# Expert stage of an eight-core layer: one-block unit first, weight pieces issued singly, down blocks in pairs, row transpositions moved

## The chip, the cores and the metric

One Trainium2 chip, eight cores, all running the same program on an eighth of the tokens each (2048 rows of 1024), with no exchange between them. The metric is the device time of the slowest core in microseconds. TensorE does matrix multiplications, ScalarE (ACT) activations and copies, VectorE (DVE) elementwise work, GpSimd (POOL) elementwise work and the software-built DMAs, and SyncE (SP) issues other DMAs.

## The reference, cut to what matters

```
xx = pad(x)[:, :-1]
xk, xv, xr = (x * mix + xx * (1 - mix) for mix in (time_mix_k, time_mix_v, time_mix_r))
kv = (xk @ Wk.T) * (xv @ Wv.T);  r = xr @ Wr.T
state = kv_t + decay * state;    o_t = r_t * (time_first * kv_t + state)
x = layernorm(x + (norm(o) * ln_g + ln_b) @ Wo.T)

scores = sigmoid(x @ gate_w.T)             # 8 experts, the best 2 of each row
sel = top_k(scores + bias, 2);   w_t = score of the row for a chosen expert, else 0
for e in range(8):
    h = square(relu((x * w_t) @ w_up[e].T))      # 1024 -> 2048
    out += h @ w_down[e].T                       # 2048 -> 1024
x = layernorm(x + out)
```

A row whose expert was not chosen contributes nothing, so the kernel computes only the 4096 (row, expert) pairs of each core. How many fall to each expert depends on the data: about 512, for no expert over 547.

## The kernel before

The first part (the projections, the recurrence, the output projection, the first layer norm, the gate and the ranking of rows by expert) ends at about 540 us and is not touched but for one table. The last part (both results of each row gathered and added, second layer norm) begins when the last down block is done, at about 1290 us. The change lies in the expert stage between them.

**Blocks, units, groups.** The pairs are sorted by expert into 40 blocks of 128 rows. Blocks form units that share one expert's weights: 4 units of four blocks, 8 of two, 8 of one. Units form 8 groups of five blocks (`GROUPS`, a unit is (width, number)): groups 0 to 3 are a four and a one, groups 4 to 7 are two twos and a one. `MEMBERS[g]` lists a group's units in their order. VectorE builds the assignment at run time (L723 to L845): an expert with over 384 rows takes a four (experts 0 to 3) or two twos (experts 4 to 7), and an expert with over 512 rows takes the one-block unit (1, e) besides. A unit that nobody takes is idle. It is computed all the same, on whatever weights lie in its set, and its output is read by nobody.

**Weights.** An expert's weights are four quarters (two of up, two of down) of two pieces each; a piece is 128 x 4096, read as f32 (2.10 MB) and written as bf16 (1.05 MB). SBUF holds two sets of four quarters; group g uses set g % 2. In `LOADED` VectorE notes for each unit, in the order in which the set's units run, the expert that it uses (an idle unit is given the one that its set held before, L823 to L828). Where a unit's expert is the one that the set holds already, the row numbers in `WIDX` are moved outside the table (`OUTSIDE`, L837): the indirect DMA of `load` (L1154) is issued, moves nothing, and still raises its semaphore. `first_load` (L1146) fetches expert 0 into set 0 and expert 1 into set 1 by plain DMAs.

**What sets the order.** All of it is written out by hand, engine by engine. POOL issues each load when TensorE has freed the quarter: an up quarter when the set's previous unit has done that half of its up work (`p_up`), a down quarter when that unit's last block has done that half (`p_dn`). POOL's transfers run in one queue. In group g POOL gathers the rows of group g + 1 (`gather`), then issues the up quarters of the group's later units and of the first unit of group g + 2, and then the down quarters of the same units.

**TensorE.** `up_unit` multiplies a unit's rows by its up quarters in pieces (hidden chunk by chunk, 512 columns of PSUM); ACT applies relu, DVE squares into `HT`. `down_block` makes 16 matmuls for each half of the output of one block, and DVE casts the two halves (L929). `rows_t` transposes a block of the next group's rows (8 matmuls); ACT copies it to `XTT` (L1093), and the next transposition waits for that copy, since both use the same bank. In a group all ups come first, then all downs with one `rows_t` behind each block.

## Time and profile before

| | us |
|---|---|
| median of 3 runs | 1378.41 (1374.5 to 1389.07) |
| the profiled execution | 1369.59 |
| its span on the slowest core (core 1) | 1368.0 |
| spans of cores 0 to 7 | 1360.6, 1368.0, 1365.6, 1359.2, 1360.9, 1348.5, 1359.1, 1340.0 |
| granted TensorE clock, mean by core | 0.845 to 0.858 |

A profile page gives busy times of the engines over the span, and lines of the kernel with their mean duration and the idle time of the engine just before them, with what ended that idle time. A timeline row has its start, the busy time of a run of equal instructions, the engine, the line, the operation with its operands, the count, and in brackets the idle time before it. The operands are named W (the weight sets and all that shares their memory), F (the other large buffer), U (PSUM). Some matmul records are missing from the trace, so a count may be 31 for 32.

### The profile page before, as it was taken

To read this page: it belongs to the slowest core of one execution; us is meant where nothing else is said; L and a number is where in the kernel's file an instruction comes from. 1 tells how busy PE (TensorE), PEld (TensorE's weight loads), DVE (VectorE), ACT (ScalarE), POOL (GpSimd) and SP (SyncE) were. 2 spreads that over 40 slices of the span, in tenths; PEclk is the share of its full clock that TensorE was granted. 3 is DMA by queue.
4 is the path that set the end of the run, shared out by engine and by line. 5 is a ranking of instruction groups with operands and counts; after the bars stand their busy time and mean duration, and the time that the engine had idled before them with its cause. 6 is when DMAs were issued, how large, how long until landed. Compare 5 with 4: busy or idle time off the path is not lost.

```text
span 1368.0 us, 17059 instructions; the slowest of 8 cores (1340.0 to 1368.0 us)
## 1 busy us (share of the span) xinstructions
PE 965.2 (71%) x6037; PEld 550.9 (40%) x6037; DVE 521.1 (38%) x1163; ACT 305.7 (22%) x468; POOL 349.0 (26%) x313
## 2 busy tenths in 40 slices
PE   0453968789689662818999998985686785999600
PEld 0121424445445361305454543554345544667200
DVE  4196966849656435101121213111121111112177
ACT  0000215252152330201121212121112111222056
POOL 3013130401300202502422213141231222211284
PEclk9986989988799755768999999997898988999955
DMA  9911011121011911896767788664735627000477
GB/s 246 197 54 56 14 62 59 39 104 32 16 47 39 174 50 39 152 174 110 141 132 138 148 155 166 110 128 90 139 68 117 122 55 148 11 30 9 144 240 261
DMA packets 46482, 144.25 MB, mean 105 GB/s; under 512 B 19904, under 2 KB 20032, under 8 KB 37056
## 3 DMA queue, kind: packets, MB, share of 16 engines
q0 software_dynamic: 32720, 96.67, 38.1%
q1 hardware_dynamic: 13680, 46.49, 9.8%
q8 instruction: 50, 0.82, 0.2%
q14 instruction: 32, 0.26, 0.1%
HBM read 428.43 MB, written 23.07 MB: 330 GB/s over the span
## 4 chain that ended last, share of the span: by engine, by line
PE 53%; DMA 17%; issue 14%; DVE 9%; ACT 3%; POOL 2%; another core or an unknown queue 2%; DVEq 0%; ACTq 0%; POOLq 0%; SPq 0%
PE U L425 17%; PE U L410 17%; DMA W<-wx,WIDX 13%; PE U L228 9%; PE U L334 4%; DMA W<-wk 3%; PE U L248 2%; DVE W L473 2%; POOL W L1168 2%; PE U L238 1%; PE U L387 1%; ACT W L1047 1%; DVE W L482 1%; DVE W L514 1%
## 5 line engine op out<-in xcount | busy, mean ns | idle before, releaser
L410 PE MATMUL U<-F,W 128*128 128x128 bf16 (+2 forms) x2560 | 307.5, 284 | 99.3 <-DMA W<-wx,WIDX 84.1
L425 PE MATMUL U<-W,F 128*128 128x512 bf16 x1280 | 286.6, 382 | 32.8 <-DMA W<-wx,WIDX 32.7
L1168 POOL DMA_INDIRECT W<-wx,WIDX x160 | 159.2, 995 | 533.6 <-PE U L410 261.7
L410 PEld LDWEIGHTS U<-F,W 128*128 128x128 bf16 x2560 | 217.2, 102 | 188.7 <-issue 132.1
L228 PE MATMUL U<-F,W 128*128 128x512 bf16 x896 | 214.2, 401 | 66.4 <-DMA W<-wk 41.0
L922 DVE TENSOR_TENSOR F<-F 128x512 bf16<-128x512 bf16 x160 | 68.0, 426 | 340.2 <-ACT F L1086 332.9
L425 PEld LDWEIGHTS U<-W,F 128*128 128x128 bf16 x1280 | 123.6, 98 | 181.1 <-issue 42.9
L228 PEld LDWEIGHTS U<-F,W 128*128 128x128 bf16 x896 | 91.3, 102 | 180.5 <-issue 94.8
L1086 ACT ACTIVATE F<-U 128x512 bf16<-128x512 f32 x160 | 94.8, 597 | 307.7 <-PE U L410 272.2
L929 DVE CAST F<-U 128x1024 bf16<-128x1024 f32 x40 | 49.0, 1224 | 278.6 <-PE U L425 247.8
L1134 POOL TENSOR_TENSOR W<-F 128x512 f32<-128x512 f32 x40 | 52.1, 1306 | 260.3 <-DVE F L450 178.9
L450 DVE SCALAR_TENSOR_TENSOR F<-W,CONST,F 128x512 bf16<-128x512 f32 x112 | 104.4, 944 | 12.7 <-POOL W L1134 12.7
L1093 ACT ACTIVATE F<-U 128x1024 bf16<-128x1024 bf16 x40 | 41.0, 1024 | 299.8 <-PE U L387 258.6
L334 PE MATMUL U<-W 128*128 128x512 bf16 x256 | 65.4, 423 | 0.0
L1006 ACT ACTIVATE W<-U 128x512 f32<-128x512 f32 x40 | 23.4, 593 | 180.3 <-PE U L228 180.3
L1181 POOL DMA_INDIRECT F<-x,IDX x40 | 39.1, 978 | 87.7 <-DVE IDX L845 77.1
L467 DVE TENSOR_TENSOR W<-U,W 128x512 f32<-128x512 f32 x40 | 27.4, 685 | 61.2 <-PE U L228 55.6
L1240 POOL DMA_INDIRECT W<-y,PI x32 | 44.0, 1376 | 21.2 <-DMA y<-F 12.9
L473 DVE TENSOR_TENSOR_SCAN W<-DEC,STATE,W 128x512 f32<-128x512 f32 x32 | 47.2, 1474 | 1.4 <-DVE W L467 1.4
L248 PE MATMUL U<-CONST,W 128*128 128x8 f32 x256 | 38.6, 287 | 12.6 <-ACT W L1021 8.2
L1142 POOL TENSOR_TENSOR W<-W,F 128x1024 f32<-128x1024 f32 x16 | 42.2, 2662 | 15.4 <-DMA W<-xr 15.4
L248 PEld LDWEIGHTS U<-CONST,W 128*128 128x128 f32 x256 | 39.3, 239 | 15.2 <-issue 14.2
(186 smaller groups left out, 601.1 us busy)
## 6 DMA issues: line engine op xcount, KB each, us to landing
W<-wx POOLq DMA_DIRECT2D x16, 1024.0 KB
F<-xt SPq DMA_DIRECT2D x5, 2052.0 KB, 10.5
y<-F SPq DMA_DIRECT2D x40, 256.0 KB
W<-xr SPq DMA_DIRECT2D x16, 512.0 KB, 3.5
out<-W SPq DMA_DIRECT2D x16, 512.0 KB
W<-wo SPq DMA_DIRECT2D x1, 4096.0 KB, 31.7
x<-W SPq DMA_DIRECT2D x16, 256.0 KB, 2.0
F<-x POOLq DMA_DIRECT2D x1, 4096.0 KB, 16.3
```

The costliest lines, as they stand in the source:

```text
L228: ins = T_.matmul(P[bank], w[:, kc, mc * 128:(mc + 1) * 128], x[:, kc, :], start=(kc == 0), stop=(kc == KC - 1))
L248: ins = T_.matmul(P[7][:, j * 8:(j + 1) * 8], GT[:, k, :], c("gate", k * 8, k * 8 + 8), start=(k == 0), stop=(k == KC - 1))
L334: ins = T_.matmul(P[2 + 2 * (j % 2) + n], O[:, kc, j * 128:(j + 1) * 128], WOT[:, kc, n * 512:(n + 1) * 512], start=(kc == 0), stop=(kc == ...
L410: ins = T_.matmul(P[q % 3][:, i * cols:(i + 1) * cols], w[:, k, (hb % 8) * 128:(hb % 8 + 1) * 128], XTT[g % 2][:, k, off:off + cols], star ...
L425: ins = T_.matmul(P[4 + 2 * (blk % 2) + half], HT[:, k, off:off + 128], w[:, k, :], start=(k == 0), stop=(k == HC - 1))
L450: V.scalar_tensor_tensor(dst[t % 2][:, kc, :], D[kc % 2], c(tm, kc, kc + 1), XT[:, kc, 0:TT], ALU.mult, ALU.add).then_inc(*up(name, t, kc))
L473: V.tensor_tensor_scan(A[i], view(DEC, mc, [0, TT]), KV[i], STATE[:, mc:mc + 1] if t > 0 else 0.0, ALU.mult, ALU.add).then_inc(*up("v_scan ...
L922: V.tensor_tensor(HT[:, piece * each:(piece + 1) * each, off:off + cols], rows, rows, ALU.mult).then_inc(*up("v_h", q))
L929: V.tensor_copy(YB[blk % 3], U[2 + blk % 2][:, :]).then_inc(*up("v_yb", blk))
L1086: S.activation(RE[q % 2], P[q % 3], AF.Relu).then_inc(*up("a_relu", q))
L1134: G.tensor_tensor(D[kc % 2], XT[:, kc, 1:TT + 1], XT[:, kc, 0:TT], ALU.subtract).then_inc(*up("g_d", t, kc))
L1168: G.indirect_dma_start(SLOT[q][:, k * 4096:(k + 1) * 4096], None, wx_d, bass.IndirectOffsetOnAxis(WIDX[:, col:col + 1], 0), bounds_check=l ...
```

## The change

1. In every group the one-block unit comes first: `[(1, g), (4, g)]` and `[(1, g), (2, ..), (2, ..)]`. The table that is written from PSUM into `LOADED` is permuted to match.
2. `load` and `first_load` issue one piece, not two; `held` issues both. POOL's order in group g is now: the up quarters of the later units, and behind each of them one piece of the down quarters of group g + 1's first unit; then the down quarters of the later units, and behind each one piece of the up quarters of group g + 2's first unit; then the row gather of group g + 2. Of set 1's first load only the two up quarters stand ahead of group 0; the other four pieces stand between the loads of group 0.
3. Down runs two blocks side by side: half 0 of both, then half 1 of both (`down_half`, `down_unit`).
4. The row transpositions stand in two bunches: two behind the up work of the group's first unit (`EARLY = 2`), three behind its down work; ACT's copies likewise.

```diff
-GROUPS = [[(4, g), (1, g)] for g in range(4)] + [[(2, 2 * g - 8), (2, 2 * g - 7), (1, g)] for g in range(4, 8)]
+GROUPS = [[(1, g), (4, g)] for g in range(4)] + [[(1, g), (2, 2 * g - 8), (2, 2 * g - 7)] for g in range(4, 8)]
+EARLY = 2
...
+            def down_unit(n):
+                eng.wait_ge(*at("v_h", PFIRST[n + 1] - 1))
+                pair = min(2, WIDTH[n])
+                for b in range(FIRST[n], FIRST[n + 1], pair):
+                    for half in range(2):
+                        for blk in range(b, b + pair):
+                            down_half(n, blk, half)
...
                     up_unit(n)
+                    if n == MEMBERS[g][0] and g + 1 < NGRP:
+                        for b in range(EARLY):
+                            rows_t(GBLK * (g + 1) + b)
                 for n in MEMBERS[g]:
-                    for b in range(WIDTH[n]):
-                        down_block(n, b)
-                        if g + 1 < NGRP:
-                            rows_t(FIRST[n] + b + GBLK)
+                    down_unit(n)
+                    if n == MEMBERS[g][0] and g + 1 < NGRP:
+                        for b in range(EARLY, GBLK):
+                            rows_t(GBLK * (g + 1) + b)
...
-            V.tensor_copy(view(LOADED, NOW, [HALF, 2], [2, 2]), view(U[3], 16, [4, 2], [8, 2])
+            V.tensor_copy(view(LOADED, NOW + 1, [HALF, 2], [2, 2]), view(U[3], 16, [4, 2], [8, 2])
...
+            def held(n, quarter):
+
+                load(n, quarter, 0)
+                load(n, quarter, 1)
...
-            for quarter in range(4):
-                first_load(1, quarter)
-            load(MEMBERS[0][0], 3)
+            held(MEMBERS[0][0], 3)
+            for quarter in range(2):
+                first_load(1, quarter, 0)
+                first_load(1, quarter, 1)
             for g in range(NGRP):
-                if 0 < g < NGRP - 1:
-                    gather(g + 1)
-                for parts in ((0, 1), (2, 3)):
-                    for n in MEMBERS[g][1:] + (MEMBERS[g + 2][:1] if g + 2 < NGRP else []) \
-                            + (MEMBERS[1][:1] if g == 0 else []):
-                        for quarter in parts:
-                            load(n, quarter)
+                parts = [(quarter, part) for quarter in (2, 3) for part in range(2)]
+                for n in MEMBERS[g][1:]:
+                    for quarter in (0, 1):
+                        held(n, quarter)
+                        if g + 1 < NGRP:
+                            quarter, part = parts.pop(0)
+                            load(MEMBERS[g + 1][0], quarter, part) if g > 0 else first_load(1, quarter, part)
+                if g + 1 < NGRP:
+                    for quarter, part in parts:
+                        load(MEMBERS[g + 1][0], quarter, part) if g > 0 else first_load(1, quarter, part)
+                parts = [(quarter, part) for quarter in (0, 1) for part in range(2)]
...
+                for n in MEMBERS[g][1:]:
+                    for quarter in (2, 3):
+                        held(n, quarter)
+                        if g + 2 < NGRP:
+                            quarter, part = parts.pop(0)
+                            load(MEMBERS[g + 2][0], quarter, part)
+                if g + 2 < NGRP:
+                    for quarter, part in parts:
+                        load(MEMBERS[g + 2][0], quarter, part)
+                    gather(g + 2)
```

TensorE, group 7, up work, in the program before. U0 and U1 hold the up results, and the width of a row tells the unit: 128x256 a two, 128x128 the one.

```order
L410 MATMUL U1<-F8,W8 128x256 x16
L410 MATMUL U0<-F8,W8 128x128 x64
L410 MATMUL U1<-F8,W8 128x128 x32
L410 MATMUL U0<-F8,W8 128x128 x32
L425 MATMUL U3<-W8,F8 128x512 x32
```

The same engine from the down work of group 4 to that of group 5 in the changed program (L388 transposes rows, L411 is up, L422 down).

```order
L422 MATMUL U2<-W8,F8 128x512 x32
L388 MATMUL U1<-CONSTB,F8 128x128 x24
L422 MATMUL U3<-W8,F8 128x512 x16
L422 MATMUL U2<-W8,F8 128x512 x16
...
L411 MATMUL U0<-F8,W8 128x128 x32
L411 MATMUL U1<-F8,W8 128x128 x32
L411 MATMUL U0<-F8,W8 128x128 x64
L388 MATMUL U1<-CONSTB,F8 128x128 x16
L411 MATMUL U1<-F8,W8 128x256 x16
L411 MATMUL U0<-F8,W8 128x256 x32
```

The one-block unit has moved from behind the twos to the group's head, in up and in down, two transpositions stand together behind its up and three behind its down, and the wide down work alternates between the two blocks' banks in runs of 16.

POOL, group 4 in the program before, from the row gather on: two rows for each quarter, up quarters of the second two, of the one, and of group 6's first unit, then (waiting for `p_dn`) the down quarters.

```order
L1181 DMA F<-x,IDX 128x1024 [waits p_xt] x5
L1168 DMA W<-wx,WIDX 128x4096 [waits p_up]
L1168 DMA W<-wx,WIDX 128x4096
L1168 DMA W<-wx,WIDX 128x4096 [waits p_up]
L1168 DMA W<-wx,WIDX 128x4096
```

POOL, group 4 in the changed program, between the row gathers of groups 5 and 6 (the `p_dn` rows up to the first x3 are single pieces of group 5's down quarters).

```order
L1195 DMA F<-x,IDX 128x1024 [waits p_xt] x5
L1177 DMA W<-wx,WIDX 128x4096 [waits p_up] x2
L1177 DMA W<-wx,WIDX 128x4096 [waits p_dn]
L1177 DMA W<-wx,WIDX 128x4096 [waits p_up] x2
L1177 DMA W<-wx,WIDX 128x4096 [waits p_dn]
L1177 DMA W<-wx,WIDX 128x4096 [waits p_up] x2
L1177 DMA W<-wx,WIDX 128x4096 [waits p_dn]
L1177 DMA W<-wx,WIDX 128x4096 [waits p_up] x2
L1177 DMA W<-wx,WIDX 128x4096 [waits p_dn] x3
```

Where up to eight pieces of the other groups' first units stood together, one stands now behind each pair of a later unit's pieces; the row gather has gone from the head of the group's list to its end.

## Rows read from the trace of the kernel before

**Rows 1.** The page: span; busy time of TensorE; costly lines; the software queue.
```profile
span 1368.0 us, 17059 instructions; the slowest of 8 cores (1340.0 to 1368.0 us)
PE 965.2 (71%) x6037; PEld 550.9 (40%) x6037; DVE 521.1 (38%) x1163; ACT 305.7 (22%) x468; POOL 349.0 (26%) x313
...
q0 software_dynamic: 32720, 96.67, 38.1%
...
L410 PE MATMUL U<-F,W 128*128 128x128 bf16 (+2 forms) x2560 | 307.5, 284 | 99.3 <-DMA W<-wx,WIDX 84.1
L425 PE MATMUL U<-W,F 128*128 128x512 bf16 x1280 | 286.6, 382 | 32.8 <-DMA W<-wx,WIDX 32.7
...
L929 DVE CAST F<-U 128x1024 bf16<-128x1024 f32 x40 | 49.0, 1224 | 278.6 <-PE U L425 247.8
```

**Rows 2.** Core 6, lines 410 and 425: what ended TensorE's idle time (us, times).
```profile
  DMA W<-wx,WIDX: 94.6, 11
...
  DMA W<-wx,WIDX: 29.1, 14
```

**Rows 3.** Spans and granted clock of the cores.
```profile
core 1: 1368.0 us, clock 0.853
...
core 6: 1359.1 us, clock 0.853
```

**Rows 4.** Core 6, timeline of TensorE, groups 0 and 1 (start, busy, idle before).
```profile
548.81 28.74 PE L410 MATMUL U<-F,W 128*128 128x512 bf16 x125 [0.22 <-issue]
619.87 8.71 PE L410 MATMUL U<-F,W 128*128 128x128 bf16 x128 [42.31 <-DMA W<-wx,WIDX]
628.63 6.85 PE L425 MATMUL U<-W,F 128*128 128x512 bf16 x31
635.32 0.61 PE L387 MATMUL U<-CONSTB,F 128*128 128x128 bf16 x8
635.77 7.07 PE L425 MATMUL U<-W,F 128*128 128x512 bf16 x31
...
666.59 27.57 PE L410 MATMUL U<-F,W 128*128 128x512 bf16 x125
```

**Rows 5.** Core 6, timeline of TensorE, groups 4, 5 and 7.
```profile
937.15 19.22 PE L410 MATMUL U<-F,W 128*128 128x256 bf16 x192 [14.80 <-DMA W<-wx,WIDX]
...
985.60 9.96 PE L425 MATMUL U<-W,F 128*128 128x512 bf16 x31 [8.05 <-DMA W<-wx,WIDX]
...
1025.18 7.07 PE L410 MATMUL U<-F,W 128*128 128x256 bf16 x48 [3.08 <-ACT F L1086]
...
1208.75 31.68 PE L410 MATMUL U<-F,W 128*128 128x256 bf16 x320
1241.16 3.73 PE L410 MATMUL U<-F,W 128*128 128x128 bf16 x64 [0.72 <-DMA W<-wx,WIDX]
...
1274.35 7.08 PE L425 MATMUL U<-W,F 128*128 128x512 bf16 x31 [0.83 <-DMA W<-wx,WIDX]
```

**Rows 6.** Core 1, stretches: length, busy by engine, clock, DMA share, GB/s written.
```profile
590.00:600.00 10.00, 0.00 (x0) 0.00 (x0) 0.00 (x0) 0.00 (x0) 0.00 (x0) 0.58 1.01 173
600.00:610.00 10.00, 0.00 (x0) 0.00 (x0) 0.00 (x0) 0.00 (x0) 0.00 (x0) 0.50 1.04 174
...
1230.00:1240.00 10.00, 10.00 (x94) 8.96 (x92) 2.24 (x7) 3.58 (x6) 2.09 (x3) 1.00 0.02 2
...
1290.00:1300.00 10.00, 0.65 (x3) 0.10 (x1) 1.22 (x1) 0.00 (x0) 0.14 (x1) 0.73 1.01 383
```

**Rows 7.** Core 6, timeline of POOL: the first load behind half of unit (1, 0).
```profile
625.77 0.99 POOL L1168 DMA_INDIRECT W<-wx,WIDX  x1 [45.16 <-PE U L410]
627.06 0.99 POOL L1168 DMA_INDIRECT W<-wx,WIDX  x1 [0.30 <-issue]
```

**Rows 8.** Core 6, timeline of TensorE: row transpositions back to back.
```profile
540.74 1.01 PE L387 MATMUL U<-CONSTB,F 128*128 128x128 bf16 x8 [1.26 <-ACT F L1093]
```

More of the change, by code:

```diff
@@ L1102, in _ @@
                         relu(q)
+                    if n == MEMBERS[g][0] and g + 1 < NGRP:
+                        for b in range(EARLY):
+                            rows_t(GBLK * (g + 1) + b)
                 if g + 1 < NGRP:
-                    for b in range(GBLK):
+                    for b in range(EARLY, GBLK):
                         rows_t(GBLK * (g + 1) + b)
@@ L1144, in _, with first_load, load @@
             last_row = G.to_reg(NE * 8 * 128 - 1)
-            def first_load(s, quarter):
+            def first_load(s, quarter, part):
                 q = 4 * s + quarter
-                for k in range(2):
-                    row = 1024 * s + 256 * quarter + 128 * k
-                    G.dma_start(SLOT[q][:, k * 4096:(k + 1) * 4096], wx_d[row:row + 128, :]
-                                ).then_inc(wsem[q], 16)
-            def load(n, quarter):
+                row = 1024 * s + 256 * quarter + 128 * part
+                G.dma_start(SLOT[q][:, part * 4096:(part + 1) * 4096], wx_d[row:row + 128, :]
+                            ).then_inc(wsem[q], 16)
+            def load(n, quarter, part):
                 g = OFGROUP[n]
```

57 lines of the change are left out of this document (31 added, 26 removed).

## The prediction

> **What bounds the kernel now.** I read the page first: TensorE is busy for 965 us of the span of 1368, and the two lines of the expert stage, L410 (up) and L425 (down), make 594 of them and wait 84.1 + 32.7 = 117 us for weight transfers [rows 1]. The same two sums on core 6 are 94.6 and 29.1 us [rows 2]. So the stage is a TensorE stage with about 120 us of weight waits in it, and it is the same on every core; core 1 is the slowest, core 6 is 9 us shorter [rows 3].
>
> Where the waits are: on core 6 one of 42.31 us behind the first four-block unit [rows 4], and in groups 4 to 6 waits of 8 to 15 us twice a group (14.80 and 8.05 in group 4) [rows 5]. None of them is for weights that are really fetched. Unit (2, 1) needs the same expert as (2, 0); its loads name rows outside the table and move nothing. But their semaphores come up behind the real pieces that POOL queued earlier (two quarters of group 5 and five row gathers). Queue order is the cause. In the last group, where nothing is prefetched, the queue is idle (DMA share 0.02 [rows 6]) and the same empty loads cost 0.72 us [rows 5]. That each expert is fetched once is in the queue's bytes: 8 experts of 8.39 MB, 6.3 for three projections, 10.5 and 8.4 for the two kinds of row gathers, 4.2 for the residual and 0.1 make the 96.67 MB [rows 1].
>
> A real piece is 1.05 MB written. With the queue full the core writes 173 to 174 GB/s [rows 6], so a piece takes 6.05 us and a quarter (two pieces) 12.1.
>
> **What the change does, part by part.**
>
> *Order of the units.* The one-block unit (1, g) now runs first and is the one whose weights are prefetched; the four-block or two-block units follow and are expected to hold. Here the data decides. A one-block unit belongs to expert g only if that expert has over 512 rows on this core (the table gives each expert one four and a one for the fifth block). Otherwise the unit is idle, and the table's scan gives an idle unit the expert that its set held before, that of group g - 2. Its prefetch is then empty, and the fetch of expert g moves to the next unit, inside the group, where it can be issued only as (1, g) frees its quarters. The reference's first layer on the given inputs gives these rows per expert on core 6: 531, 527, 502, 512, 497, 519, 499, 509. Experts 2, 3, 4, 6, 7 have no one-block unit (experts 0 and 1 are in place from the start whatever happens). So core 6 has **five late loads**. The others: core 0 {3, 6}, core 1 {5, 6, 7}, cores 2 and 3 {2, 5, 6}, core 4 {3, 6, 7}, core 5 {2, 6, 7}, core 7 {2, 6}. Before, the unit in front was never idle, so no core had any.
>
> *A group with its weights there.* The single pieces between the empty loads put at most one real piece (6 us) ahead of any empty one. An empty load lands 4.4 us after its trigger: the last two-block unit of group 7 ends at 1208.75 + 28.0 = 1236.75 and what waits for its release runs at 1241.16 [rows 5]. Each empty load thus lands 10 to 12 us after its trigger, and TensorE has 13 us or more of work (4.4 left of the one, 2.2 of transpositions and half an up unit of 13.8 or 7) before it needs it: no wait. Lengths: up of a four 27.6 and of a one 8.8 [rows 4], of two twos and a one 28.0 + 7.4 [rows 5]; down 6.9 per block and 0.45 per row transposition (628.63 to 635.32 to 635.77 [rows 4]).
>
> *Row transpositions.* They stood singly between down blocks, where the copy by ACT was hidden. Now two stand together and three together. Transpositions back to back wait 1.26 us each for ACT [rows 8], so three such waits, 3.9 us, are added per group. A group is then 27.6 + 8.8 + 5 x 6.9 + 5 x 0.45 + 3.9 = 77.1 us (fours) or 76.1 (twos), and the last 69.9.
>
> *Down side by side.* The same matmuls in another order with the same banks: no time. The cast of the first block of a pair has 3.5 us before its bank is wanted, and took 1.22 [rows 1]. With that cover gone it would be 1.2 us per pair, 16 in all.
>
> *Start.* Set 1's first load is eight pieces that stood ahead of the first empty load; core 6 waited until 619.87 [rows 4]. Now four of them do: 619.87 - 4 x 6.05 = 595.7. But the four-block unit now stands behind that wait (before, it ran ahead of it). 595.7 + 2 (cold clock) + 27.6 = 625.3 for the first down, against 628.63, and + 38.5 of down = 663.8 for group 1, against 666.59. The start gives 3 us only.
>
> *Without late loads*, core 6 would be: three groups of 77.1, three of 76.1, one of 69.9, and 5.6 in group 5, where TensorE waits for VectorE's table work (3.08 before [rows 5]) and now meets it earlier: 535.2. TensorE would end at 1199 where it ended at 1274.35 + 7.08 = 1281.4 [rows 5]: a gain of 82 on this core, 79 where group 3 also meets such work.
>
> *A late load.* Times from the group's start. The trigger for quarter 0 is half of (1, g), 4.4; POOL starts 1.4 us after such a trigger (625.77 for 624.3 [rows 7]). With the empty load's 4.4 and the quarter's 12.1, less about half a us of overlap, it lands 16 us after its trigger, at 20.4. TensorE is ready at 8.8 + 2.2 = 11.0: wait 9.4. Quarter 1 lands 12.1 behind it, at 32.5, or at 38.5 if the piece between is real (next group live). It is wanted after 1.8 of slow clock and half an up unit, at 36.0 (four) or 29.2 (two): wait 0 or 2.5 in a four, 3.3 or 9.3 in a two. Quarter 2 is freed 3.45 into down and lands at 19.4; TensorE is ready at 6.9 + 3 x 0.45 + 2 x 1.3 = 10.8: wait 8.6. Quarter 3 lands 12.1 and one output write (0.26 MB, 1.5 us) later, at 33.0, or 39.0 if the group after the next is live; it is wanted at 28.1: 4.9 or 10.9. After each wait of 8 us and more the clock is at its lower level: 9.96 us for a down block after 8.05 idle and 19.22 against 17.7 [rows 5]; I take 1.8. Core 6:
> group 2: 9.4 + 0 + 8.6 + 4.9 + 2 x 1.8 = 26.5;
> group 3: 9.4 + 0 + 8.6 + 10.9 + 5.4 = 34.3;
> group 4: 9.4 + 9.3 + 8.6 + 4.9 + 5.4 = 37.6;
> groups 6 and 7: 9.4 + 3.3 + 8.6 + 4.9 + 3.6 = 29.8 each. Sum 158.
>
> **Sum.** 663.8 + 535.2 + 158 = 1357.0 for TensorE's end, 75.6 later than 1281.4. The tail hangs on it: core 6 takes 1359.1 + 75.6 = 1434.7, and with 1.6 outside the span (1369.59 - 1368.0) 1436. The profiled execution lies 8.8 us under the median of the runs shown; I add half of that: 1440. Bounds of the price: the most that a stretch moves is 383 GB/s [rows 6], there without a cast, and a quarter reads 4.19 MB, so it takes 10.9 us at least; at most it takes 12.1 and has the five row gathers (1.31 MB, 7.5 us) in front.
> The same terms on the other cores: 0: 1355, 1: 1379, 2: 1398, 3: 1391, 4: 1378, 5: 1366, 7: 1335.
>
> The row for the rate is 174 GB/s written, 348 read, on 8 cores at once. The Trainium skill, page "DMA: Bandwidth & Descriptors", section Bandwidth, says that its rates hold for one core of a pair, and that two which stream together get about half of some 716 GB/s each. By that rule a late quarter, read while the neighbour is quiet, would go at up to 425 GB/s of reading, 9.9 us, and the sum would be some 45 us lower. No row here shows a core that loads weights alone.
>
> **Rivals.**
> - *Core 6's expert 3 is live.* It stands at 512 rows and 513 are wanted; a near tie that falls otherwise in bf16 moves it. Then 34.3 goes and group 2 gets 2.5: 1408. Nothing in the profile decides it.
> - *Late quarters are faster*, since the cores no longer load in step. For: 383 GB/s once [rows 6]. Against: that stretch casts nothing. At 10.9 us for a quarter each of the four legs is 1.2 shorter, and the piece between by 0.6: 5 to 6 us per late load, 1412. The rule of the page named above is this case.
> - *Late quarters queue behind row gathers.* A gather of five stands at the end of each group's list; if it is still running when quarter 0 is issued, up to 6 us more each: 1470. Against: it is issued early in the down work in groups 2 and 3.
> - *Faster: the change does what it says.* If the one-block units were live, or their prefetch real, core 1 is the slowest at 1368 - 79 and the time 1291. It decides by the count of late loads on the slowest core: 79/31.6 = 2.5. Cores 0 and 7, with two, must come out slightly shorter; core 6 with five cannot, unless the table works otherwise than I read it.
> - *Late loads wait at quarters 0 and 2 only*, 18 us each: 1440 - 158 + 90 = 1372. Against: quarter 3 follows quarter 2 by 12.1 and one pair of half blocks covers 6.9.
>
> **How the numbers follow.** Chances: five late loads as priced 0.57; expert 3 live 0.15; faster quarters 0.12; gathers in front 0.08; as it says 0.05; two waits only 0.03. The predicted time is the likeliest, 1440. The range takes the first four with their spread, 1402 to 1470. Over 1% is what a measurement can tell: faster 0.05, within 1% 0.03, slower 0.92.
>
> **What the profile afterwards would show.** In core 6, TensorE waits of about 9 us behind the one-block unit in up and in down, in groups 2, 3, 4, 6, 7 and none in 1 and 5; real weight traffic in the last group, where DMA was idle; waits for weights of some 170 us instead of 124. Spans that differ over the cores by the count of late loads, core 6 the longest by 30 us or more. The chain ends through weight loads. Three waits of 1.3 us for ACT per group. It is wrong if the cores stay within 2% of each other, or if core 0 or 7 is as long as core 6.

## The result and the profile after

The changed kernel takes 1449.05 us (median of 4 runs, 1441.17 to 1535.49), the kernel before beside it 1377.88 (4 runs, 1374.5 to 1389.07). The ratio is 1.048, with a 95% interval of 1.039 to 1.058: slower by about 5%. The forecast was 1440, range 1402 to 1470. The profiled execution took 1444.34. In some executions of these kernels the cores of one die show a lower granted clock and take some per cent longer; where that is so, the numbers of single cores below are those of the other die, called undisturbed.

The cores' spans and clocks after, against 1340.0 to 1368.0 before:

```profile
core 0: 1371.1 us, clock 0.851
core 1: 1406.9 us, clock 0.840
core 2: 1421.0 us, clock 0.836
core 3: 1431.8 us, clock 0.833
core 4: 1401.4 us, clock 0.845
core 5: 1403.2 us, clock 0.842
core 6: 1442.7 us, clock 0.833
core 7: 1370.8 us, clock 0.848
```

They are no longer alike: core 6, with five late loads, is 72 us longer than cores 0 and 7, with two each. (A late load: the one-block unit in front is idle, its prefetch moves nothing, and the expert's weights are fetched inside the group.) The page of the slowest core, in the lines that answer to [rows 1]:

```profile
span 1442.7 us, 17066 instructions; the slowest of 8 cores (1370.8 to 1442.7 us)
...
PE 969.1 (67%) x5964; PEld 555.7 (39%) x6037; DVE 521.1 (36%) x1163; ACT 305.5 (21%) x468; POOL 348.1 (24%) x313
...
L411 PE MATMUL U<-F,W 128*128 128x128 bf16 (+2 forms) x2548 | 300.7, 282 | 86.1 <-DMA W<-wx,WIDX 85.7
L422 PE MATMUL U<-W,F 128*128 128x512 bf16 x1248 | 295.3, 397 | 72.0 <-DMA W<-wx,WIDX 70.2
```

The work is the same. The waits for weights on core 6 are 85.7 + 70.2 = 155.9 us (forecast some 170) where they were 94.6 + 29.1 = 123.7 [rows 2], 32 more. The core grew by 84. Most of the rest stands with the row transpositions: the row of their line on core 6, before and then after.

```profile
L387 PE MATMUL U<-CONSTB,F 128*128 128x128 bf16 x320 | 26.4, 230 | 11.6 <-DMA F<-x,IDX 6.6 <-ACT F L1093 5.1
```

```profile
L388 PE MATMUL U<-CONSTB,F 128*128 128x128 bf16 x320 | 28.1, 239 | 58.7 <-ACT F L1101 42.2 <-DMA F<-x,IDX 16.5
```

Their waits for ACT went from 5.1 to 42.2 and those for gathered rows from 6.6 to 16.5: 47 us more. Down is busy 9 longer (295.3 against 286.6 before on this core), at a slower clock behind the waits. 32 + 47 + 9 less the 6.5 that the up line of before had waited for ACT is 82.

Core 6, timeline of TensorE (start, busy, line, operands, idle before). First group 1, which has no late load, then group 2, which has one:

```profile
597.62 29.56 PE L411 MATMUL U<-F,W 128*128 128x512 bf16 x125 [27.51 <-DMA W<-wx,WIDX]
...
665.74 7.31 PE L411 MATMUL U<-F,W 128*128 128x128 bf16 x128
...
674.86 0.61 PE L388 MATMUL U<-CONSTB,F 128*128 128x128 bf16 x8 [1.36 <-ACT F L1101]
675.52 27.57 PE L411 MATMUL U<-F,W 128*128 128x512 bf16 x125
...
743.45 7.31 PE L411 MATMUL U<-F,W 128*128 128x128 bf16 x128
...
752.57 0.61 PE L388 MATMUL U<-CONSTB,F 128*128 128x128 bf16 x8 [1.36 <-ACT F L1101]
765.93 29.04 PE L411 MATMUL U<-F,W 128*128 128x512 bf16 x125 [12.75 <-DMA W<-wx,WIDX]
794.81 7.07 PE L422 MATMUL U<-W,F 128*128 128x512 bf16 x31
...
815.73 9.20 PE L422 MATMUL U<-W,F 128*128 128x512 bf16 x31 [9.55 <-DMA W<-wx,WIDX]
829.03 22.57 PE L422 MATMUL U<-W,F 128*128 128x512 bf16 x94 [4.10 <-DMA W<-wx,WIDX]
```

Both groups start with the one-block unit (7.31 us) and two transpositions. In group 1 the four-block unit follows at once; in group 2 TensorE stands 12.75 us for quarter 0 of expert 2, then 9.55 for quarter 2 behind the one's down, then 4.10 for quarter 3: 26.4 us of waits, and slow-clock starts behind them (29.04 for 27.57, 9.20 for 7.07). And in group 7, where the kernel before had an idle queue and waited 0.72 [rows 5, 6]:

```profile
1261.53 7.31 PE L411 MATMUL U<-F,W 128*128 128x128 bf16 x128
1280.43 9.02 PE L411 MATMUL U<-F,W 128*128 128x256 bf16 x64 [11.59 <-DMA W<-wx,WIDX]
...
1332.02 8.77 PE L422 MATMUL U<-W,F 128*128 128x512 bf16 x31 [13.70 <-DMA W<-wx,WIDX]
1344.73 22.57 PE L422 MATMUL U<-W,F 128*128 128x512 bf16 x94 [3.95 <-DMA W<-wx,WIDX]
```

TensorE ends at 1344.73 + 22.57 = 1367.3, 85.9 later than before, and the rest of the span hangs on it.

### The profile page after: what moved, and what is told of

Same layout as the page of the kernel before. It is cut to its first block, busy times and chain, and to the rows that moved or that the text cites. A ratio compares the mean times of both kernels' runs of the same rounds, so it can differ in the third digit from the quotient of the medians.

```text
span 1442.7 us, 17066 instructions; the slowest of 8 cores (1370.8 to 1442.7 us)
## 1 busy us (share of the span) xinstructions
PE 969.1 (67%) x5964; PEld 555.7 (39%) x6037; DVE 521.1 (36%) x1163; ACT 305.5 (21%) x468; POOL 348.1 (24%) x313
## 4 chain that ended last, share of the span: by engine, by line
PE 49%; DMA 21%; issue 12%; DVE 11%; ACT 3%; POOL 2%; another core or an unknown queue 1%; DVEq 1%; ACTq 0%; POOLq 0%; SPq 0%
PE U L422 17%; PE U L411 17%; DMA W<-wx,WIDX 16%; PE U L229 7%; PE U L335 3%; DMA W<-wk 3%; DVE W L481 2%; PE U L249 2%; POOL W L1177 1%; DMA W<-wx 1%; PE U L239 1%; DVE W L490 1%; ACT W L1055 1%; DVE F L458 1%
## 5 line engine op out<-in xcount | busy, mean ns | idle before, releaser
L411 PE MATMUL U<-F,W 128*128 128x128 bf16 (+2 forms) x2548 | 300.7, 282 | 86.1 <-DMA W<-wx,WIDX 85.7
L422 PE MATMUL U<-W,F 128*128 128x512 bf16 x1248 | 295.3, 397 | 72.0 <-DMA W<-wx,WIDX 70.2
L411 PEld LDWEIGHTS U<-F,W 128*128 128x128 bf16 x2560 | 216.4, 101 | 169.8 <-issue 94.6
L229 PE MATMUL U<-F,W 128*128 128x512 bf16 x875 | 209.1, 397 | 67.5 <-DMA W<-wk 41.2
L422 PEld LDWEIGHTS U<-W,F 128*128 128x128 bf16 x1280 | 129.1, 101 | 234.3 <-issue 98.1
L1094 ACT ACTIVATE F<-U 128x512 bf16<-128x512 f32 x160 | 95.3, 597 | 555.0 <-PE U L411 540.8
L229 PEld LDWEIGHTS U<-F,W 128*128 128x128 bf16 x896 | 90.7, 102 | 178.1 <-issue 85.9
L388 PE MATMUL U<-CONSTB,F 128*128 128x128 bf16 x320 | 28.1, 239 | 58.7 <-ACT F L1101 42.2
L335 PE MATMUL U<-W 128*128 128x512 bf16 x248 | 61.7, 412 | 1.1 <-issue 0.9
L1195 POOL DMA_INDIRECT F<-x,IDX x40 | 38.3, 956 | 87.0 <-DVE IDX L853 75.1
L1279 POOL DMA_INDIRECT W<-y,PI x32 | 42.9, 1342 | 26.2 <-DMA y<-F 16.7
L388 PEld LDWEIGHTS U<-CONSTB,F 128*128 128x128 bf16 x320 | 22.0, 106 | 64.6 <-issue 63.0
## 6 DMA issues: line engine op xcount, KB each, us to landing
F<-x POOLq DMA_DIRECT2D x1, 4096.0 KB, 16.6
```

Source lines behind the costliest of these rows:

```text
L229: ins = T_.matmul(P[bank], w[:, kc, mc * 128:(mc + 1) * 128], x[:, kc, :], start=(kc == 0), stop=(kc == KC - 1))
L335: ins = T_.matmul(P[2 + 2 * (j % 2) + n], O[:, kc, j * 128:(j + 1) * 128], WOT[:, kc, n * 512:(n + 1) * 512], start=(kc == 0), stop=(kc == ...
L388: ins = T_.transpose(PB[3][:, k * 128:(k + 1) * 128], XG[:, blk % RING, k * 128:(k + 1) * 128], IDB)
L411: ins = T_.matmul(P[q % 3][:, i * cols:(i + 1) * cols], w[:, k, (hb % 8) * 128:(hb % 8 + 1) * 128], XTT[g % 2][:, k, off:off + cols], star ...
L422: ins = T_.matmul(P[4 + 2 * (blk % 2) + half], HT[:, k, off:off + 128], w[:, k, :], start=(k == 0), stop=(k == HC - 1))
L1094: S.activation(RE[q % 2], P[q % 3], AF.Relu).then_inc(*up("a_relu", q))
```

## The experiments

Two theories stood at the outset. **Late loads**: an idle unit in front makes its prefetch empty, and the fetch of the expert falls inside the group. **Rival: order, bunches or pairs by themselves** cost the time, whatever is loaded. The ratios below are to the kernel before, timed on the same chip; its medians there were 1376 to 1388. One caution for single cores: idle time put down to "issue" (TensorE waits for nothing that the profile shows) stands, in every profiled execution, on the cores of one die and hardly on the other. Where it matters I name the cores without it; the last section has the numbers.

**adopt: the late loads taken away, nothing else.** The scan of the table is preceded by three VectorE operations that give an idle unit the expert of the unit behind it. The prefetch is then real and the next unit's loads are empty.

```diff
+            V.tensor_scalar(view(RT, 0, [1, NLIST]), LOADED[:, NOW:NOW + NLIST], 0.0, None, ALU.is_equal
+                            ).then_inc(*up("v_tab", "idle0"))
...
+            V.tensor_tensor(view(RT, 64, [1, NLIST - 1]), view(RT, 0, [1, NLIST - 1]),
+                            LOADED[:, NOW + 1:NOW + NLIST], ALU.mult).then_inc(*up("v_tab", "next"))
...
+            V.tensor_tensor(LOADED[:, NOW:NOW + NLIST - 1], LOADED[:, NOW:NOW + NLIST - 1],
+                            view(RT, 64, [1, NLIST - 1]), ALU.add).then_inc(*up("v_tab", "adopt"))
```

> The changed kernel with one rule added to the table: an idle unit is given the expert of the unit that runs after it in its set, so its weights are prefetched and the next unit holds. Theory 1 (late loads of idle one-block units make the loss): on every core the waits of about 9 us behind the one-block unit, in up and in down, go; every group takes what the groups without a late load took on core 7 (76 to 87 us), TensorE ends at about 1230 and the time is about 1310 us, all cores within 2%. Theory 2 (the loss lies in what all cores share: unit order, bunched row transpositions, down in pairs): the time stays above 1380 and core 6 stays long.

The median of six runs is 1380.06 and the lowest 1349.05, both above the 1310 expected. The undisturbed cores of the lowest (0 to 3) agree with it: their spans are 1296.5, 1289.4, 1305.8 and 1312.1, against 1371 to 1432 for the same cores in the changed kernel. Core 1, group 2 and the first of group 3:

```profile
735.27 7.31 PE L411 MATMUL U<-F,W 128*128 128x128 bf16 x128
...
744.38 0.61 PE L388 MATMUL U<-CONSTB,F 128*128 128x128 bf16 x8 [1.36 <-ACT F L1110]
744.86 27.79 PE L411 MATMUL U<-F,W 128*128 128x512 bf16 x128
...
813.00 7.31 PE L411 MATMUL U<-F,W 128*128 128x128 bf16 x128
...
826.75 1.01 PE L388 MATMUL U<-CONSTB,F 128*128 128x128 bf16 x8 [5.99 <-ACT F L1110]
```

No wait for weights in group 2; its length is 77.7 us. From group 1 on the seven groups of this core take 76.0, 77.7, 83.1, 79.8, 85.9, 79.4 and 71.6, in sum 553.6. Behind the start, the largest wait for weights left is 1.8 us. So the late loads are what makes the changed kernel slow. Without them the undisturbed cores are some 5% under the kernel before; no run shows that for all eight cores, where the lowest is 2% under it and the median level with it. These seven lengths are the base from which a late load can be priced, core by core, in the changed kernel (length of the group minus the base):

| core | g2 | g3 | g4 | g5 | g6 | g7 |
|---|---|---|---|---|---|---|
| 6 (forecast) | 26.5 | 34.3 | 37.6 | | 29.8 | 29.8 |
| 6 | 30.3 | 29.8 | 28.3 | | 25.4 | 34.2 |
| 0 | | 26.1 | | | 34.9 | |
| 1 | | | | 16.0 | 30.6 | 29.9 |
| 2 | 41.5 | | | 31.8 | 37.3 | |
| 3 | 44.4 | | | 32.5 | 38.3 | |
| 4 | | 25.4 | | | 35.3 | 41.3 |
| 5 | 36.4 | | | | 34.1 | 38.7 |
| 7 | 41.6 | | | | 28.7 | |

The blanks are groups whose one-block unit is live; they lie between 2.5 under and 8.3 over the base, so a single price is no more exact than that. The late groups are those that the routing of the reference gave for each core, 24 of them, 33 us each on average.

**order_back: the old order of units and its table, the rest of the change kept.**

```diff
-GROUPS = [[(1, g), (4, g)] for g in range(4)] + [[(1, g), (2, 2 * g - 8), (2, 2 * g - 7)] for g in range(4, 8)]
+GROUPS = [[(4, g), (1, g)] for g in range(4)] + [[(2, 2 * g - 8), (2, 2 * g - 7), (1, g)] for g in range(4, 8)]
```

> The changed kernel with the units in the old order (four or twos first, one last) and the table to match; single pieces, pairs and bunched transpositions stay. Theory 1: the unit in front is never idle, so no late loads; and if queue order was the cause of the old waits, the waits of 8 to 15 us in groups 4 to 6 go too, since at most one real piece stands ahead of an empty load: about 1310 us, all cores within 2%. If the one-block unit in front is itself needed to cover the queue, waits of some 5 us a group come back behind the first unit: about 1340. Theory 2 for unit order alone: faster than the changed kernel by what the order costs, but not on cores 0 and 7 only by 70 us.

1347.38, ratio 0.970 (0.963 to 0.976); in the profiled execution, 1330.33, all cores are alike (1305.0 to 1328.8). It is faster than before although no idle unit adopts anything. The median is 7 above the higher of the two values expected (1310, 1340), the profiled execution between them: the small waits are there in groups 4 to 6 (on core 1: 4.15, 4.19 and 7.00 in group 4). The three other parts together are a gain; the order of the units turned it into a loss.

**all_late: every group from 2 on gets a late load.** All one-block units count as idle in the weights' table; the kernel thereby leaves out the right weights for the fifth blocks of live experts.

```diff
-            V.tensor_copy(view(LOADED, NOW, [HALF, 2], [2, 2]), view(U[3], 48, [1, 2], [2, 2])
+            V.memset(view(LOADED, NOW, [HALF, 2], [2, 2]), 0.0
...
-            V.tensor_copy(view(LOADED, NOW + 4, [HALF, 2], [3, 2]), view(U[3], 52, [1, 2], [2, 2])
+            V.memset(view(LOADED, NOW + 4, [HALF, 2], [3, 2]), 0.0
```

> The changed kernel with every one-block unit treated as idle in the weights table, so each core has a late load in all six groups 2 to 7 (the fifth blocks of live experts are computed on other weights). Theory 1: all cores alike, each late load 32 us: cores 0 and 7, with two before, get about 125 us longer (to 1495), core 6, with five, about 30 (to 1475); time near 1500. If a late quarter is slower when the neighbouring cores load in step with it (12 us against 10), the waits behind the one-block unit grow from 9 to 11 us and each late load costs 36 to 40: near 1530. Theory 2: no change from 1445.

1508.83 (1502.84 to 1510.62), ratio 1.088 (1.083 to 1.093). On the undisturbed cores 0 to 3 the spans are 1444.2, 1430.4, 1434.3 and 1421.1; the difference between cores by their routing is gone. They are some 60 under the 1500 expected, which the median meets only because the cores of the other die took longer. Core 1 is 1430.4 - 1289.4 = 141 us over `adopt` for six late loads, 23 to 24 each and not 32. Its groups 2 to 7 take 101.5 to 104.4. In part they are cheaper because no group is live here, so that no real piece stands between two late quarters. In group 2 the wait for quarter 3 is 4.43 us on this core, and 4.10 on core 6 of the changed kernel, whose groups 3 and 4 are idle in front too; on its cores 2, 3, 5 and 7, where they are live, it is 9.48, 8.38, 10.19 and 9.21. Groups 3 and 5 are cheap for another reason, met again below: the wait for VectorE in the base covers theirs (18.8 and 16.7 over it). Group 7, with nothing to cover or to stand between, costs 29.9 on core 1 both here and in the changed kernel.

What a core can load depends on its neighbour. Stretches of core 1, then of core 0, of this kernel (each counted from its own core's start; length; busy time of PE, PEld, DVE, ACT, POOL; clock; DMA share; GB/s written):

```profile
745.00:750.00 5.00, 0.61 (x8) 0.46 (x8) 0.42 (x1) 2.10 (x3) 3.92 (x5) 0.80 1.01 208
...
755.00:760.00 5.00, 3.73 (x9) 1.35 (x10) 0.00 (x0) 0.01 (x1) 0.00 (x0) 0.50 1.09 165
```

```profile
745.00:750.00 5.00, 5.00 (x92) 4.92 (x89) 1.27 (x3) 1.43 (x4) 2.54 (x3) 1.00 0.18 47
...
755.00:760.00 5.00, 0.00 (x0) 0.00 (x0) 0.00 (x0) 0.00 (x0) 1.67 (x2) 0.50 1.07 162
```

Core 1 writes 208 GB/s while core 0 is quiet, and 165 when both load. Core 3 writes 211 in the first of these stretches while core 2 is quiet (52), so it is the other core of the pair that counts, not the load of the chip.

**swap_only: the new order and its table alone, on the kernel before.** `GROUPS` and the four permuted copies into `LOADED`, as in the diff of the change; pieces in pairs, gather at the head, single down blocks and spread transpositions stay.

> The kernel before with the new unit order and its table, and nothing else: this is the part of the change that makes late loads. Theory 1: late loads in the same groups of the same cores as in the changed kernel (core 6: 2, 3, 4, 6, 7; core 7: 2, 6), and the old queue order on top, with up to four pieces and five gathers ahead of the late quarters: each late load costs at least the 30 us it cost in the changed kernel, so core 6 ends at 1368 - 0 to 30 of old waits that coincide + 150, near 1490, and core 7 at about 1400. Theory 2 (late loads come from the single pieces): core 6 is not longer than core 7.

1562.34 (1561.69 to 1567.47), 178 us over the kernel before beside it (1383.95), and on every core (1498.7 to 1560.3). Both values expected were too low, that of core 7 by 100. Core 7's groups 3 and 4, both live, wait as well, directly behind the one-block unit:

```profile
949.94 29.95 PE L410 MATMUL U<-F,W 128*128 128x512 bf16 x128 [22.94 <-DMA W<-wx,WIDX]
...
1063.10 30.00 PE L410 MATMUL U<-F,W 128*128 128x256 bf16 x256 [26.93 <-DMA W<-wx,WIDX]
```

By POOL's order, the empty loads of the unit behind the one stand behind up to four real pieces and a row gather there, and the one covers only 7.31 us.

**swap_adopt: the same with the table of `adopt`.** The swap of `swap_only` and the three VectorE operations above.

> The kernel before with the new order of the units, its table, and the idle unit in front taking the next unit's expert, so that no group has a late load; everything else as before (pieces in pairs, gather at the head of the list, down block by block). It tells what the 180 us of the order alone are made of. Theory: empty loads behind four queued real pieces and a gather, in every group, live or not. Then taking the late loads away gives little: in the kernel with the order alone core 6 with five late loads was 1527 and core 7 with two 1506, 7 us for each, so this comes to 1480 to 1500 on all cores. Rival, late loads as the price, as in the changed kernel (25 to 34 us each): core 6 loses 5 x 29.6 = 148 and comes to 1380, core 7 with two to 1447.

The profiled execution took 1529.86 (another 1534.58; ratio of these 1.115, 1.110 to 1.121), with all cores at 1516.7 to 1528.3; the two others took 1622.71 and 1633.05. Core 6 is at 1522.1 where it was 1527.0 with five late loads, core 7 at 1526.7 where it was 1506.5. From group 1 to TensorE's end core 6 is 14 us shorter (747.0 against 760.7), core 4 is 35 longer, and the mean of the eight cores is the same within 1 us (747 and 746). So taking the late loads away brings nothing here. The rival is out; the expected 1480 to 1500 is 30 too low. Core 1, up and down of group 0, then of group 1:

```profile
619.02 29.73 PE L410 MATMUL U<-F,W 128*128 128x512 bf16 x128 [59.61 <-DMA W<-wx,WIDX]
...
666.87 8.97 PE L425 MATMUL U<-W,F 128*128 128x512 bf16 x32 [10.77 <-DMA W<-wx,WIDX]
...
728.84 29.44 PE L410 MATMUL U<-F,W 128*128 128x512 bf16 x128 [23.34 <-DMA W<-wx,WIDX]
...
776.61 8.72 PE L425 MATMUL U<-W,F 128*128 128x512 bf16 x32 [10.98 <-DMA W<-wx,WIDX]
```

Groups 1 to 5 wait 23 to 27 us in up and 10 to 15 in down, for loads that move nothing. So a late load has a price only where the queue is otherwise clear. The order of the units and the three other parts interact, and neither has a price of its own (us; the last entry is of single cores):

| | the other parts as before | the other parts changed |
|---|---|---|
| old unit order | 1378 | 1347 |
| new order | 1562 | 1449 |
| new order, idle unit adopts | 1530 | 1289 to 1312 (undisturbed cores) |

**adopt_queue: `adopt` with the old order of POOL's list** (pairs of down blocks and bunches kept), so that the queue's order is tested without the rest.

```diff
+                if 0 < g < NGRP - 1:
+                    gather(g + 1)
...
+                for parts in ((0, 1), (2, 3)):
+                    for n in MEMBERS[g][1:] + (MEMBERS[g + 2][:1] if g + 2 < NGRP else []) \
+                            + (MEMBERS[1][:1] if g == 0 else []):
+                        for quarter in parts:
+                            held(n, quarter)
```

> The kernel of adopt (no late loads) with POOL's order of before: the row gather at the head of a group, both pieces of a quarter together, and the up or down quarters of the group after the next all behind the later units' empty loads of the same kind. Theory 1 (an empty load waits for every real piece ahead of it): in groups 4 to 6, behind the first two, the empty load of the second two meets four pieces and five gathers, so waits of 8 to 15 us twice a group come back as they were before, some 60 to 80 us over adopt on each core: a TensorE end near 1280 where adopt has 1213 on core 1. Rival (the one-block unit in front covers them): under 10 us more than adopt.

1509.87 (1508.13 and 1511.61), ratio 1.091 (1.082 to 1.100). The direction is right, the size was far too small: core 1 is at 1486.5, 197 over `adopt`. Core 1, group 3:

```profile
906.43 4.14 PE L411 MATMUL U<-F,W 128*128 128x128 bf16 x67
911.08 0.22 PE L411 MATMUL U<-F,W 128*128 128x128 bf16 x1 [0.51 <-issue]
...
934.01 1.01 PE L388 MATMUL U<-CONSTB,F 128*128 128x128 bf16 x8 [11.02 <-DMA F<-x,IDX]
```

The waits for weights, which I had counted, are 62 us longer than in `adopt` on this core, 25 of them at the start. What came besides is a wait for the gathered rows: with two transpositions already behind the first unit (`EARLY = 2`), a gather at the head of the group's list is too late, 11.02 us here and 66.5 in all on this core (14.6 in `adopt`). The bunches need the gather where the change put it. And the one-block unit, 7.31 us elsewhere, took 16.6 (906.43 to 922.99), part of it in single matmuls with gaps of 0.5 to 1.2 us that wait for nothing the profile shows. Core 5 of the same execution has no such gaps. It waits for the rows instead, 19.42 us, and starts the four-block unit 29.9 us after its one-block unit began, where core 1 takes 30.7:

```profile
908.01 7.31 PE L411 MATMUL U<-F,W 128*128 128x128 bf16 x128
934.74 1.01 PE L388 MATMUL U<-CONSTB,F 128*128 128x128 bf16 x8 [19.42 <-DMA F<-x,IDX]
...
937.88 29.28 PE L411 MATMUL U<-F,W 128*128 128x512 bf16 x128
```

Its waits for gathered rows are 131.5 us in all, and from group 1 to TensorE's end it takes 717.2 us against 715.3 on core 1. So the rows are the limit in that stretch, and the gaps lie inside the wait for them.

**adopt_single: `adopt` with down block by block.**

```diff
-                pair = min(2, WIDTH[n])
+                pair = 1
```

> The kernel of adopt with down work block by block again, not two side by side. Theory 1: the same matmuls; the quarter 3 of the unit is then wanted 3.5 us after quarter 2 and not 7, and its empty load lands 4.4 us after the trigger at the earliest and behind one real piece, so waits of 1 to 4 us behind the first half block appear: 10 to 25 us over adopt. Rival (pairs are worth nothing): the same as adopt within 3 us on an undisturbed die.

1370.54, ratio 0.988 (0.982 to 0.993), cores 1322.6 to 1369.2. From group 1 to TensorE's end core 0 takes 603.8 us against 554.1 in `adopt`, core 1 598.3 against 553.6; core 5, the shortest, takes 581.0. That is 27 to 50 us over `adopt` where 10 to 25 were expected. Cores 4 to 7 have no "issue" time in this run; they take 581.0 to 595.7 against 551.0 to 554.1 on cores 0 to 3 of `adopt`, which have none either. On core 5 L422 waits 30.6 us for weights where it waits 4.2 on core 1 of `adopt`, and is busy for 290.7 instead of 284.1: the expected waits behind the first half block, and some slower clock behind them. Core 5, group 1:

```profile
720.74 24.33 PE L422 MATMUL U<-W,F 128*128 128x512 bf16 x112 [2.50 <-DMA W<-wx,WIDX]
```

Waits of this kind are 1.4 to 3.5 us in groups 1 to 5, as expected; not expected was another of 6 us in each of groups 4 and 5, in the last two-block unit. Cores 0 and 1 lose more, with "issue" time and longer waits of the transpositions for ACT besides; why is open. Pairs give quarter 3 twice the cover (two blocks' halves, 7 us) and are a gain.

**adopt_rows: `adopt` with the transpositions spread**, one behind each half of a pair of down blocks.

```diff
+                        if g + 1 < NGRP and (pair == 2 or half == 1):
+                            rows_t(b + GBLK + (half if pair == 2 else 0))
```

> The kernel of adopt with the row transpositions spread as before (one behind each run of a half of a pair of down blocks, one behind the one-block unit's down). Theory 1 and the forecast's price of the bunches, three ACT waits of 1.3 us a group: 27 us less than adopt, and up to 10 more for the waits of about 6 us in groups 3 and 5 behind VectorE's table work and for the slow clock after the bunches: about 1280 us. Rival (the bunches fill waits that are there anyway): same as adopt.

One run took 1313.76; the other three took 1337.62 to 1400.18. The undisturbed cores of the profiled one are at 1284.1 to 1312.6. Core 1 takes 541.7 from group 1 on against 553.6: 12 us of the 33 that its waits for ACT come to from group 1 on; expected were 27 to 37 and a time of 1280. The rest went into new waits, since the bunch had covered quarter 2 of the unit behind:

```profile
726.85 8.75 PE L422 MATMUL U<-W,F 128*128 128x512 bf16 x32 [3.31 <-DMA W<-wx,WIDX]
```

**adopt_mix: one transposition behind the first up, two behind its down, one behind each half of the next pair.**

```diff
-EARLY = 2
+EARLY = 1
...
+                        if g + 1 < NGRP and n == MEMBERS[g][1] and b == FIRST[n]:
+                            rows_t(GBLK * (g + 1) + 3 + half)
```

> The kernel of adopt with the bunches thinned: one row transposition behind the first unit's up work, two behind its down work, one behind each half of the next unit's first pair. Three fewer... two of three ACT waits a group go (2.6 us in seven groups, 18 us) and the waits of 6 us behind VectorE's table work in groups 3 and 5 shrink to what the up work cannot cover (about 2 each): 20 to 26 us less than adopt. adopt_rows gave back what it won as waits of 3.5 us for quarter 2 behind the one-block unit's down, since nothing stood there; here two transpositions (2.2 us) stand there, so 1.3 us a group of it stay: net 12 to 18 us under adopt, near 1200 for TensorE's end on core 1.

One run of 1312.27 with cores 1272.9 to 1310.6; the other three took 1343.72 to 1394.83. Core 1 takes 540.8 from group 1 on, core 0 538.4 against 554.1: 13 to 16 us, as expected. On these two cores it is no better than the full spread (541.7 and 539.6), but they have 22 and 11 us of "issue" time in this run. The cores without it, 4 to 7, take 532.8 to 542.8, those of `adopt_rows`, 0 to 3, 539.6 to 547.3: in the mean 6 us better, though the two overlap.

**order_rows: `order_back` with spread transpositions**, the combination that the runs pointed to.

> The old order of the units with its table, single pieces, pairs of down blocks, and the row transpositions behind each half of the down work again instead of in two bunches. Theory that the bunches cost about what they did in the new order: there, spread transpositions made core 1 some 12 us shorter from group 1 on (553.6 to 541.7), less than the 30 of the counted waits, because the bunches had also filled waits for weights. Here a four-block unit runs ahead of the first empty load and covers it without filler, so more of the 30 should come out: 15 to 25 us under the 1347 of the kernel with the bunches, 1322 to 1332. Rival, that the bunches are cover here too (the last unit's down quarters are wanted 6 us after they are freed, with nothing between): waits of 3 to 8 us for weights take their place in the later groups, and the time stays at 1340 to 1350.

1326.1 (1323.58 to 1327.45), ratio 0.966 (0.963 to 0.968), cores 1300.6 to 1322.0. By the median it is 21 us under `order_back`, within 1322 to 1332; but the kernel before was also 12 faster in that batch, and the two ratios (0.970 and 0.966) overlap. From group 1 to TensorE's end core 1 takes 573.5 against 581.0, core 6 583.0 against 601.4. So 7 to 18 us, and part of the bunch's cost returns as waits, which were the rival's: one of 4 to 5.5 us in each of the first groups, for a quarter that is wanted right after it is freed.

```profile
726.04 5.00 PE L422 MATMUL U<-W,F 128*128 128x512 bf16 x16 [5.49 <-DMA W<-wx,WIDX]
```

It is the best version that held its time in every run: 3.4% under the kernel before, 8% under the changed one.

## Why the prediction was right, and where not

**Which loads are late** held: groups 2, 3, 4, 6 and 7 of core 6, none in 1 and 5, and the groups forecast on the seven other cores. Expert 3 of core 6, at 512 rows, was idle. `adopt` shows that these loads are the cause and `all_late` that more of them cost more.

**The sum for core 6** came within 10 us of the measured end of TensorE, 1357.0 against 1367.3. In part that is luck, since its terms missed both ways:
- start: group 1 at 665.74, forecast 663.8, + 1.9;
- groups without late loads: 553.6 by `adopt`, forecast 535.2, + 18.4. **This term was mis-sized most.** Group 3 also waits 6 us for VectorE's table work, which I had noted and not added (5.99 behind the transposition); group 5 has the wait that was counted and 2 us of slow clock behind it; in groups 2 and 6 the down work behind the bunch takes 29.5 and 29.3 us where 27.8 is its time at full clock; and 7.4 us of short weight waits, none over 1.8, remain where the prediction has "no wait". Against this, the up work of the one is 7.31 us: the 8.8 of the prediction stood behind a wait of 42.31 [rows 4], so at the lower clock, and made each of the three groups with a four 1.5 too long;
- late loads: 148.0, forecast 158, - 10.

1357.0 + 1.9 + 18.4 - 10 = 1367.3.

**Single late loads** went less well. Of the four waits of group 2 that at quarter 0 is 12.75 (forecast 9.4): TensorE is ready at 9.7 and not 11.0, as the one takes 7.31, and the quarter lands at 22.5 and not 20.4, while core 7 loads too (its own lands at 20.2). Quarter 2 waits 9.55 (8.6), quarter 3 4.10 (4.9). Groups 3 and 4 are 4.5 and 9.3 below their price. In group 3 the wait for VectorE covers 6.18 us of the one for quarter 0 (4.02 left), and the base contains it already. Quarter 3 of group 3, behind a real piece, is 12.92 (10.9). In group 4 the real piece between came to 6.94 (9.3 forecast) and quarter 3 to 0.99 (4.9). Group 6 is 4.4 below: with core 7 quiet the core writes 220 to 224 GB/s, and quarter 3 is there in time (4.9 forecast). Group 7 is 4.4 above: there is no next group and so no transposition, which I counted as cover there (2.2 in up, 3.95 in down). The rows have 11.59 for 9.4 and 13.70 for 8.6. **The term for a real piece between two late quarters** held in kind: in group 6 quarter 1 waits 5.1 to 10.1 us on the four cores whose group 7 is live (0, 2, 3, 7) and 2.2 to 4.0 on the others; forecast 9.3 and 3.3.

**Three waits of 1.3 us a group for ACT** are 1.36, 1.32 and 1.32. Their real cost is smaller, since they also cover loads (`adopt_rows`: 12 of 33).

**Down side by side at no cost** was wrong to the good side: no loss in the cast, and a gain of 27 to 45 us against single blocks, by cores without "issue" time, once the loads are prefetched.

**The other cores** were forecast too short, core 3 by 41, core 7 by 36, core 5 by 37. So core 6 is the longest by 11 us and not by the 30 or more that the prediction names. I took core 6's gain of 79 to 82 from each. The base was 18 too small, and core 7 had ended TensorE at 1263.0 before, not 1281.4: its gain without late loads is 1263.0 - (664.5 + 553.6) = 45. So **the sentence that cores 0 and 7 "must come out slightly shorter" failed**: they came out 10.5 and 30.8 us longer, and with 33 us per late load the point of balance is under two. Their late loads cost 26.1 and 34.9, 41.6 and 28.7.

**The rivals.** Quarters loading faster (0.12) is half true. With core 0 idle, core 1's group 7 is loaded at 216 GB/s, and with both cores late in group 7, core 4 gets 144 to 193 and core 5 134 to 172 (stretches of core 1, then of core 5):

```profile
1240.00:1245.00 5.00, 0.00 (x0) 0.00 (x0) 0.00 (x0) 0.00 (x0) 0.00 (x0) 0.50 1.04 216
```

```profile
1225.00:1230.00 5.00, 0.00 (x0) 0.00 (x0) 0.00 (x0) 0.00 (x0) 0.00 (x0) 0.50 1.11 172
1230.00:1235.00 5.00, 0.00 (x0) 0.00 (x0) 0.00 (x0) 0.00 (x0) 0.00 (x0) 0.50 0.92 136
```

The price follows: 29.9 and 34.2 in group 7 of cores 1 and 6, whose neighbours load little then, 41.3 and 38.7 of cores 4 and 5. In group 2, where cores 2 and 3 load together, it is 41.5 and 44.4; but cores 6 and 7, which also do, have 30.3 and 41.6, so the neighbour is not all of it. The real pieces of the next groups are the other part, by the waits for quarter 3 above (4.10 and 9.21). The page "DMA: Bandwidth & Descriptors" of the Trainium skill, section Bandwidth, states this sharing: one core alone up to 425 GB/s of reading, two of a pair about half of 716 each. The trace agrees in kind, and its own figures hold here: 2 x 216 = 432 read alone, a little above 425, and 2 x 162 to 165 = 324 to 330 each when both load, under the page's half of 358. The forecast's rate of 174 written lies between. Applied with the neighbour's state it would have ranked the cores better; as a gain on the whole it did not come, because the shares go both ways. Gathers in front of quarter 0 did not occur in any late group: quarter 0 lands 18.1 to 22.7 us after the group's start, forecast 20.4. "Two waits only" is out by the waits at quarters 1 and 3 above. The change doing what it says, 1291, is what `adopt` does on its undisturbed cores (1289 to 1312).

What neither step nor rival held: that the order of the units costs more by itself than with the other parts (178 us, `swap_only`), so that the change as a whole repairs more than half of a loss that it makes.

## What to carry to other kernels

A prefetch is worth what its table says it will fetch: before reordering units, list for each which of them really move bytes with the data at hand, and count on the slowest core. An empty load costs its place in the queue, so what stands ahead of it matters as much as a real one, and filler (bunches, pairs) has to be judged by the transfers that it covers. Test parts together as well as alone: here the new order of the units costs 178 us beside the old parts and about 100 beside the changed ones (1347 to 1449), and by single undisturbed cores nothing once the idle unit adopts (1289 to 1312 against 1305 to 1329).

## What the runs showed that I had not expected

- **A neighbour's loads.** The rates above: 203 to 224 GB/s written with a quiet neighbour, 162 to 165 when both stream, and the change from one to the other within 10 us in the same kernel.
- **TensorE starved without a wait in the profile.** In `adopt_queue`, stretches of core 1 in group 3, while POOL issues five row gathers back to back behind two pieces and the DMA share is over 1:

```profile
910.00:915.00 5.00, 1.41 (x11) 0.64 (x9) 3.53 (x17) 0.23 (x1) 3.92 (x5) 1.00 1.04 225
915.00:920.00 5.00, 2.78 (x24) 2.36 (x24) 2.47 (x15) 0.60 (x1) 1.81 (x2) 0.53 1.05 189
```

TensorE is busy for 1.41 of 5 us at full clock, and "issue" takes 38.7 us of L411's idle time on this core. A loaded queue alone does not do it: core 5 of the same execution has the same list and a DMA share of 0.98 to 1.06 behind the start of its one-block unit, and runs that unit without a gap. The idle time put down to "issue" on the three lines of the expert stage goes by die: 40 to 50 us on cores 0 to 3 of `adopt_queue` and at most 0.6 on cores 4 to 7; 13 to 21 and at most 0.2 in the changed kernel; at most 0.2 on cores 0 to 3 of `adopt` and 9 to 17 on cores 4 to 7. In `adopt_queue` it costs nothing, as shown there. What sets it is open; it is a reason to compare cores of like dies.
- **Behind some bunches the clock falls.** The three transpositions with two waits of 1.3 us are followed at times by a few microseconds at the 1.2 GHz level. Core 7 of the changed kernel, right behind such a bunch:

```profile
915.00:917.00 2.00, 2.00 (x10) 0.80 (x8) 0.00 (x0) 1.02 (x1) 1.46 (x3) 0.63 1.11 180
917.00:919.00 2.00, 2.00 (x6) 0.76 (x5) 0.00 (x0) 0.00 (x0) 1.73 (x2) 0.51 0.93 162
```

The clock column reads 0.63 and 0.51, so mostly the 1.2 GHz level, and it is back at 1.00 by 919. The down of a four then takes 29.5 us for 27.8. Other bunches pass without it; what decides is open.
